# A recommendation tower: tables loaded whole, narrower first one-hots, layer 3 on four strips, longer gram pieces, a tenth table looked up by TensorE

**Profiler page.** The page is one execution under the profiler, slowest core; times in us unless marked ns, Lnnn a source line. Parts: engine busy times, 40 slices in busy tenths (PEclk is TensorE's granted clock), DMA queues, the critical chain, the costliest instruction groups (busy, mean ns, idle before and its releaser), DMA issues.

```text
span 376.9 us, 13094 instructions
## 1 busy us (share of the span) xinstructions
PE 339.3 (90%) x6036; PEld 301.0 (80%) x6036; DVE 229.0 (61%) x163; ACT 123.9 (33%) x233; POOL 262.4 (70%) x279
## 2 busy tenths in 40 slices
PE   0645688999899999999999999999999999999986
PEld 0545678898788978898898988898998888897775
DVE  1767996995476818775576919575674938620120
ACT  2244032154305431343314430533324430543332
POOL 5878777777777777777777777777777777776000
PEclk9968599999999999999999999999999999999999
DMA  7995942422413232232424142232424142212000
GB/s 187 249 258 159 260 132 56 125 58 51 143 53 91 85 106 87 57 123 56 142 53 124 52 138 57 56 122 57 143 52 125 52 142 53 58 49 59 2 4 2
DMA packets 16042, 36.54 MB, mean 97 GB/s; under 512 B 6156, under 2 KB 7829, under 8 KB 15988
## 3 DMA queue, kind: packets, MB, share of 16 engines
q0 software_dynamic: 8704, 17.84, 18.2%
q1 hardware_dynamic: 7284, 17.86, 15.4%
HBM read 35.67 MB, written 0.01 MB: 95 GB/s over the span
## 4 chain that ended last, share of the span: by engine, by line
PE 83%; DVE 6%; ACT 4%; DMA 3%; issue 2%; SPq 1%; ACTq 0%
PE look L278 20%; PE look L280 17%; PE gram L305 13%; PE ring L327 11%; PE ring L338 8%; PE ring L289 7%; DVE oh L599 5%; PE ring L325 5%; DMA shared<-table 3%; PE ring L346 2%; ACT shared L513 2%; PE ring L314 1%; DVE lower L606 1%; ACT eT L468 1%; ACT upper L527 1%
## 5 line engine op out<-in xcount | busy, mean ns | idle before, releaser
L251 POOL DMA_INDIRECT e<-table,idx x272 | 261.6, 962 | 84.1 <-issue 79.5
L599 DVE TENSOR_SCALAR oh<-ids_b,row_of 125x1280 fp32r<-125x1280 int32 (+2 forms) x136 | 188.9, 1441 | 30.8 <-PE look L280 23.0
L278 PE MATMUL look<-oh,upper 125*128 125x256 f32 x576 | 155.7, 305 | 27.0 <-DVE oh L599 26.1
L280 PE MATMUL look<-oh,lower 125*128 125x256 f32 x576 | 146.0, 288 | 0.0
L278 PEld LDWEIGHTS look<-oh,upper 125*128 125x128 f32 x576 | 113.0, 196 | 32.5 <-issue 28.7
L280 PEld LDWEIGHTS look<-oh,lower 125*128 125x128 f32 x576 | 113.2, 197 | 0.0
L613 DVE STREAM_TRANSPOSE z<-gram 128x864 f32<-128x864 f32 x16 | 30.9, 1934 | 87.6 <-PE gram L305 87.6
L481 ACT COPY eT<-ring 128x384 f32<-128x384 f32 (+1 forms) x80 | 46.7, 605 | 47.2 <-PE ring L289 47.2
L305 PEld LDWEIGHTS gram<-eT 128*32 128x32 f32 x4096 | 45.4, 110 | 19.7 <-issue 11.6
L305 PE MATMUL gram<-eT 128*32 128x27 f32 x4096 | 56.4, 195 | 3.0 <-issue 2.5
L327 PE MATMUL ring<-zT,w1zs 126*128 126x256 f32 (+1 forms) x216 | 47.5, 355 | 0.0
(11 more groups left out here) (19 smaller groups left out, 64.9 us busy)
## 6 DMA issues: line engine op xcount, KB each, us to landing
ids_b<-ids_small SPq DMA_DIRECT2D x15, 640.0 KB
e<-table,idx POOLq DMA_INDIRECT x272
shared<-table SPq DMA_DIRECT2D x9, 448.0 KB
bT<-bottom_t SPq DMA_DIRECT2D x8, 128.0 KB
w1zs<-w1z SPq DMA_DIRECT2D x1, 756.0 KB
shared<-w SPq DMA_DIRECT2D x1, 512.0 KB
shared<-table SPq DMA_DIRECT2D x9, 52.0 KB
ids_b<-ids_small SPq DMA_DIRECT2D x1, 384.0 KB
```

The lines of the kernel that those rows point to most:

```text
L251: nc.gpsimd.indirect_dma_start(out=e[:, t % 2, s, :], out_offset=None, in_=tables[s], in_offset=bass.IndirectOffsetOnAxis(ap=idx[:, t, s:s ...
L278: nc.tensor.matmul(dst, upper[:, BASE[j] + c, :], rows, start=c == 0 and a % 2 == 0, stop=False, skip_group_check=True)
L280: last = nc.tensor.matmul(dst, lower[:, BASE[j] + c, :], rows, start=False, stop=c == NC[j] - 1, skip_group_check=True)
L599: nc.vector.tensor_scalar(oh[:, at % NSLOT, w, 0:NP], ids_b[0:CH, n % NIDS, w, :], row_of[:, c:c + 1], None, ALU.is_equal).then_inc(s_oh, 1)
```

**Starting point.**

| what | before |
|---|---|
| time, median of 3 | 380.48 us |
| profiled execution: time / span | 378.7 / 376.9 us |
| TensorE matmul busy | 339.3 us, 90% |
| VectorE busy | 229.0 us, 61% |
| GpSimd busy, idle between gathers | 262.4 us, 79.5 us |
| ScalarE busy | 123.9 us, 33% |
| TensorE busy in 20 to 30, 30 to 40, 190 to 230 us | 4.83, 3.61, 39.76 us |
| granted clock there | 0.66, 0.79, 1.00 |
| DMA in 10 to 20, 20 to 30 us | 224, 271 GB/s; busy share 0.94, 0.97 |
| first grams on the chain | 54.94 us |
| gathers issued | 3.1 to 346.3 us |

**Task.**

```python
e = jnp.stack([tbl_0[ids[:, 0]], ..., tbl_25[ids[:, 25]]], axis=1)   # 2048 samples x 26 features x 128, fp32
all_emb = jnp.concatenate([bottom_output[:, None, :], e], axis=1)    # 27 features
z = jnp.einsum('bfd,bgd->bfg', all_emb, all_emb)[:, TRIU_I, TRIU_J]  # 351 pairs
h = jnp.concatenate([z, bottom_output], axis=1)                      # 479
h = jnp.maximum(h @ W_top1 + b_top1, 0.0)                            # 512
h = jnp.maximum(h @ W_top2 + b_top2, 0.0)                            # 256
y = h @ W_top3                                                       # 1
```

**Modification.** Tables are loaded whole, without staging slots, into one large buffer whose space the weights and the later layers take over. Pair 0's sets become (1,2), (3,4), (5,6), (7,8,9) in place of (0,1), (2,3,4), (5,6,7,8); one-hot slots go from 6 to 5. Layer 3's weight is padded to 32 columns and the samples are spread over four 32-row strips of PSUM. Grams run in pieces of 64 matmuls where some had 32. Table 6 (1250 rows, ten chunks) joins the tables on chip as number 0; in pairs 2, 4, 6 and 7 TensorE looks it up, in the others it is gathered.

```diff
-SMALL = [0, 4, 7, 9, 16, 17, 20, 21, 25]
+SMALL = [6, 0, 4, 7, 9, 16, 17, 20, 21, 25]
+TEN = [2, 4, 6, 7]
...
+    def rows(t, g):
+        return GROUP[g][1] - (g == GROUPS - 1 and t // 2 in TEN)
...
+    SETS = [[(1, 2), (3, 4), (5, 6), (7, 8, 9)]]
+    SETS += [[(0, 1, 2, 3, 4), (5, 6, 7, 8, 9)] if i in TEN else [(1, 2, 3, 4, 5), (6, 7, 8, 9)] for i in range(1, PAIRS)]
+    BANK0 = [[0, 1, 2, 0]] + [[0, 0]] * (PAIRS - 1)
-    NSLOT = 6
+    NSLOT = 5
...
             sp.dma_start(idx[:], ids).then_inc(s_idx, 16)
             load_ids(0, 0)
-            load_piece(0)
...
+            load_table(1)
+            load_table(2)
+            load_ids(0, 1)
+            load_table(3)
+            load_table(4)
+            load_ids(0, 2)
+            load_table(5)
             load_bottom(0)
+            load_table(6)
+            load_ids(0, 3)
+            load_table(7)
+            load_table(8)
+            load_table(9)
+            load_ids(1, 0)
+            load_bottom(1)
+            sp.wait_ge(s_split, WHEN[5] + 1)
+            load_table(0)
+            sp.wait_ge(s_split, NS - 1)
             sp.dma_start(w1zs[:], w1z.rearrange("m p n -> p m n")).then_inc(s_w, 16)
...
+                count = (samples.stop - samples.start) // SG
                 for c in range(C2):
-                    last = nc.tensor.matmul(dst[0:1, samples], w3s[:, c:c + 1], h2[:, c, samples],
-                                            start=c == 0, stop=c == C2 - 1)
+                    for s in range(SG):
+                        part = slice(samples.start + s * count, samples.start + (s + 1) * count)
+                        last = nc.tensor.matmul(dst[FP * s:FP * (s + 1), 0:count], w3s[:, c, :], h2[:, c, part],
+                                                start=c == 0, stop=c == C2 - 1, skip_group_check=True)
...
-                look_up(i + 1, 0, [2])
-                grams(2 * i + 1, [2])
-                look_up(i + 1, 0, [3])
-                grams(2 * i + 1, [3])
...
+                look_up(i + 1, 0, [2, 3])
+                grams(2 * i + 1, range(2, 4))
+                look_up(i + 1, 0, [4, 5])
+                grams(2 * i + 1, range(4, 6))
...
                     transposes(b, 2)
-                    grams(a, [6])
                     transposes(b, 3)
-                    grams(a, [7])
+                    grams(a, range(6, 8))
                     transposes(b, 4)
...
+            one_hot(0, 0, range(5))
             split(1)
-            one_hot(0, 0, range(6))
             split(2)
...
+            split(7)
+            split(8)
+            split(9)
+            one_hot(0, 3, range(8))
+            split(0)
             one_hot(1, 0, range(4))
             pairs(0)
```

More of the change, by code:

```diff
@@ L20, in dlrm_tower @@
     NT, NS = len(tables), len(small)
-    F = 1 + NT + NS
+    F = NT + NS
     FP = 32
@@ L27, in dlrm_tower, with rows_to @@
     GROUPS = len(GROUP)
+    def rows(t, g):
+        return GROUP[g][1] - (g == GROUPS - 1 and t // 2 in TEN)
+    def rows_to(t, g):
+        return sum(rows(u, g) for u in range(t % 2, t + 1, 2))
     SG = P // FP
@@ L36, in dlrm_tower @@
     BASE = [sum(NC[:j]) for j in range(NS + 1)]
[L37 to L42, removed]
-    NSLOT = 6
-    NIDS = 2
-    STAGE = 8
-    NST = 3
+    CMAX = max(NC)
+    K0 = NC[1]
+    assert NC == [CMAX] + [K0] * (NS - 1)
+    SETS = [[(1, 2), (3, 4), (5, 6), (7, 8, 9)]]
+    SETS += [[(0, 1, 2, 3, 4), (5, 6, 7, 8, 9)] if i in TEN else [(1, 2, 3, 4, 5), (6, 7, 8, 9)] for i in range(1, PAIRS)]
+    BANK0 = [[0, 1, 2, 0]] + [[0, 0]] * (PAIRS - 1)
+    EARLY = [[1 - len(s) % 2 if i else 0 for s in SETS[i]] for i in range(PAIRS)]
+    SW = 5
+    NSLOT = 5
     RB = 3
     assert sum(n for _, n in GROUP) == NT and F <= FP and 2 * NP == 512 and C1 == 4 and C2 == 2 and KF * KT == F
-    PIECES = [(j, c, min(STAGE, NC[j] - c)) for j in range(NS) for c in range(0, NC[j], STAGE)]
-    def pieces_to(j):
-        return sum(p[0] <= j for p in PIECES)
     SEQ = [(i, s) for i in range(PAIRS) for s in range(len(SETS[i]))]
@@ L101, in dlrm_tower @@
         bT = sb("bT", [P, 2, NP], fp32)
-        shared = sb("shared", [P, NST * STAGE * D], fp32)
-        stage = shared[0:CH].rearrange("p (n c d) -> p n c d", n=NST, c=STAGE)
+        shared = sb("shared", [P, (NS - 1) * K0 * D], fp32)
         upper = sb("upper", [CH, BASE[NS], D], fp32r)
@@ L108, in dlrm_tower @@
         row_of = sb("row_of", [CH, CMAX], fp32)
-        ids_b = sb("ids_b", [P, NIDS, SW, NP], i32)
+        ids_b = sb("ids_b", [P, 2 * SW, NP], i32)
         oh = sb("oh", [CH, NSLOT, SW, NP + 8], fp32r)
[L111 to L116, removed]
+        w3s = sb("w3s", [P, C2, FP], fp32)
         b1s = sb("b1s", [P, C1], fp32)
         b2s = sb("b2s", [P, C2], fp32)
[L119 to L124, removed]
+        sizes = [KT * N1, N1, C1 * N2, C1 * NP, C2 * NP, 2 * NP, KT * NP, 2 * F * O2, 2 * FP * F]
+        at = [sum(sizes[:n]) for n in range(len(sizes) + 1)]
+        assert at[-1] <= (NS - 1) * K0 * D and at[3] == 3 * K0 * D and CMAX * D <= 2 * K0 * D
+        w1zs = shared[0:KP, at[0]:at[1]].rearrange("p (m n) -> p m n", m=KT)
+        w1rs = shared[0:D, at[1]:at[2]]
+        w2s = shared[:, at[2]:at[3]].rearrange("p (c n) -> p c n", c=C1)
+        h1 = shared[:, at[3]:at[4]].rearrange("p (c b) -> p c b", c=C1)
+        h2 = shared[:, at[4]:at[5]].rearrange("p (c b) -> p c b", c=C2)
+        y = shared[:, at[5]:at[5] + 2 * NP // SG].rearrange("p (k b) -> p k b", k=2)
+        zT = shared[0:KP, at[6]:at[7]].rearrange("p (m b) -> p m b", m=KT)
+        zc = shared[:, at[7]:at[8]].rearrange("p (k n) -> p k n", k=2)
+        z = shared[:, at[8]:at[9]].rearrange("p (k n) -> p k n", k=2)
+        whole = [shared[0:CH, at[3]:at[3] + CMAX * D].rearrange("p (c d) -> p c d", d=D)]
+        whole += [shared[0:CH, j * K0 * D:(j + 1) * K0 * D].rearrange("p (c d) -> p c d", d=D) for j in range(NS - 1)]
+        WHEN = [NS - 1, *range(NS - 1)]
         gram = ctx.enter_context(nc.psum_tensor("gram", [P, 2, 512], fp32))
@@ L135, in dlrm_tower @@
         s_idx = sem("idx_loaded")
-        s_ids = [sem(f"small_ids_loaded{n}") for n in range(NIDS)]
-        s_tab = [sem(f"piece_loaded{n}") for n in range(NST)]
+        s_ids0 = [sem(f"first_ids_loaded{s}") for s in range(len(SETS[0]))]
+        s_ids = [sem(f"small_ids_loaded{s}") for s in range(2)]
+        s_tab = [sem(f"table_loaded{j}") for j in range(NS)]
         s_upper = sem("upper_parts")
-        s_split = sem("pieces_split")
+        s_split = sem("tables_split")
         s_bT = [sem(f"bottom_loaded{k}") for k in range(2)]
@@ L171, in copied, with ids_at @@
             return {"z": s_zc, "h2": s_h2c, "y": s_yc}[name[0]], name[1] + 1
+        def ids_at(i, s, w):
+            at = SW * s if i else SETS[0][s][0] - 1
+            return ids_b[:, at:at + w, :]
         flatT = eT[:].rearrange("p k b f -> p (k b) f")
@@ L179, in load_ids, with load_table @@
             def load_ids(i, s):
[L180 to L184, removed]
-                src = ids_small[i:i + 1, j:j + w, :].to_broadcast([P, w, NP])
[L186 to L194, removed]
+                if i == 1:
+                    sp.wait_ge(s_oh, chunks_to(0, 2 + s))
+                elif i:
+                    sp.wait_ge(s_oh, chunks_to(i - 1, s))
+                w = len(SETS[i][s]) + EARLY[i][s]
+                j = SETS[i][s][0] - EARLY[i][s]
+                src = ids_small[i:i + 1, j:j + w, :].to_broadcast([P, w, NP])
+                sp.dma_start(ids_at(i, s, w), src).then_inc(s_ids[s] if i else s_ids0[s], 16)
+            def load_table(j):
+                for c, n in ((0, K0), (K0, NC[j] - K0)):
+                    if n:
+                        src = small[j][c * CH:(c + n) * CH, :].rearrange("(p c) d -> p c d", p=CH)
+                        sp.dma_start(whole[j][0:112, c:c + n], src[0:112]).then_inc(s_tab[j], 16)
+                        sp.dma_start(whole[j][112:CH, c:c + n], src[112:CH]).then_inc(s_tab[j], 16)
             def load_bottom(i):
@@ L202, in store @@
                 sp.wait_ge(s_yc, n + 1)
-                sp.dma_start(out[at:at + samples, :].rearrange("b o -> o b"),
-                             y[:, n % 2, 0:samples]).then_inc(s_out[n % 2], 16)
+                sp.dma_start(out[at:at + samples, :].rearrange("(s b) o -> s (b o)", s=SG),
+                             y[0:P:FP, n % 2, 0:samples // SG]).then_inc(s_out[n % 2], 16)
             sp.dma_start(idx[:], ids).then_inc(s_idx, 16)
             load_ids(0, 0)
-            load_piece(0)
-            load_piece(1)
-            load_bottom(0)
[L211 to L217, removed]
+            load_table(1)
[5 more added lines that the diff above has]
+            load_table(5)
+            load_bottom(0)
+            load_table(6)
[8 more added lines that the diff above has]
+            sp.wait_ge(s_split, NS - 1)
             sp.dma_start(w1zs[:], w1z.rearrange("m p n -> p m n")).then_inc(s_w, 16)
```

(108 more changed lines are left out.)

**Forecast.** The prediction took the start, then TensorE's almost gapless work, to bound the kernel, with GpSimd's gathers staying ahead: 380.5 - 6.5 (start) - 0.2 (TensorE later), about 373.8 us, range 367.5 to 379.5.

**After the run.** Run time went up by 0.63%.

The kernel after takes 382.05 us (median of 22 runs, 379.49 to 384.88) against 379.74 us for the kernel before in 22 runs beside it (378.78 to 382.84). The ratio after to before is 1.0063, with a 95% interval of 1.0046 to 1.0081: slower by 0.6%, where 373.8 us was forecast. The profiled execution of the kernel after took 383.05 us with a span of 381.2 us, so its trace lies 4.3 us above that of before, where the medians lie 2.3 us apart: gaps between the two traces show somewhat more than the usual loss.

A forecast was written before the change was run, and what follows sets the result against it.

The forecast's parts named there:

- The start: Stretch before the first grams: ninth table lands near 33 us, one-hots end near 44.5 not 51.0; gain about 6.5 us.
- GpSimd drops eight gathers; with it, they stay ahead: GpSimd's gather stream: eight fewer gathers save about 10 us, so gathers stay ahead of their last transposes despite the 6.5 us lead.
- the sum: Whole kernel: 380.5 less 6.5 us at the start and 0.2 us on TensorE later, about 373.8 us.
- its way to slower: Start: more widely shared DMA ends it 2 us later, merging and strips return half of 8.8 us; about 386 us.
- TensorE's later work: TensorE after the start: 9.5 us more look-ups against fewer transposes, faster layer 3 and merged grams; about 0.2 us less.
- layer 3 on four strips: TensorE's layer 3: 1.02 us becomes about 0.27, saving 5.3 us over seven passes and 0.8 in the tail.
- merged grams: TensorE's grams: fewer interruptions save part of the 0.2 us extra on the first look-up after a gram; about 2.7 us.

**Why the prediction was wrong.**

**Main cause.** The kernel is slower because, from about 45 us to 99 us, GpSimd's gathers for the first four tiles decide when TensorE can go on, and the change relieves the gathers only from pair 2 on. Moving the tenth table's look-ups from pair 7 to pair 1, with no work added or taken away, brought 382.05 us down to 376.52 us, and the wait for tile 3 was gone; leaving four gathers out of the first four tiles gave 376.16 us as the median of four executions between 374.52 and 380.94. The trace of the kernel after shows the mechanism: three waits for gathers of tiles 1 and 3, 1.10, 1.08 and 3.51 us long, and look-up matmuls 0.21 us apart behind the last two in place of 0.12.

**The start: right.** The forecast had the first grams about 6.5 us earlier; they came 6.7 us earlier (48.12 against 54.86 us), and on the way forecast: the tables of the last set were split at 36.5 us and its one-hots done at 43.8, where 36 and 44.5 had been named.

**"GpSimd drops eight gathers; with it, they stay ahead": this step failed.** It looked at the end of the stream, where the last transposes need it, and took the eight gathers as slack for all of the kernel. But the lead of the start is had at 48 us, and the eight are taken out of pairs 2, 4, 6 and 7. By tile 3's last gather, the 68th, none has gone. That gather was issued at 95.03 us and landed at 99.0 us, while TensorE had been idle since 95.5 us. With VectorE held up at the start, so that the first grams came 7.9 us later, the kernel lost only 1.8 us: most of the lead was worth nothing.

**The stream was also later than before, which was not in the sum.** The 29th gather was issued at 46.34 us against 42.97 us, and the 68th at 95.03 against 91.67 us, 3.36 us late both times. Single gathers around 30 to 37 us and at 44 us took 2.06, 3.81 and 2.22 us in place of 0.94, where the kernel before has one such, 2.97 us at 31.75. The forecast named crowded DMA as its way to slower, with a time of 386 us (its terms add up to 386.7), and gave it little weight. Holding back the tenth table and the weights (2.1 MB) recovered 0.9 us of the stream and no time that could be told (381.31 us), so what crowds the gathers is not settled.

**A load that TensorE itself sets off fell on the awaited gathers.** The ids for pair 2 (640 KB) go out behind a wait of SyncE's queue for pair 0's layer 1 on TensorE. The issue of that load, in the kernel after and then in the kernel before (start us, us, engine, line, operation):

```profile
93.41 0.43 SPq L202 DMA_DIRECT2D ids_b<-ids_small  x1
```

```profile
95.75 0.43 SPq L186 DMA_DIRECT2D ids_b<-ids_small  x1
```

In the kernel after it went out while tile 3's last gathers were under way, and the DMA share was 0.81 to 1.04 from 94 to 96 us. In the kernel before, and with the look-ups moved to pair 1 (96.18 us), it went out 4 us behind the issue of the last of these gathers (91.67 and 92.11 us). So part of the 3.51 us may be this load and not the gathers' pace. No run moved the load alone, and its share is not shown.

**The clock was not in the sum either.** Over 95 to 105 us the granted clock was 0.66, and over 45 to 60 us 0.77; before, 1.00 and 0.97. Twenty look-up matmuls, from 99.95 to 104.21 us, took 4.26 us in place of 20 x 0.12 = 2.4: 1.9 us behind one wait of 3.5 us. The low stretch around 57 us began before the wait of 1.08 us: from 54 to 57.2 us the granted clock was 0.50, behind the wait of 1.10 us and a pause of 1.85 us in pair 0's grams that the profile puts down to issue. A granted clock of 0.50 is the level of 1.2 GHz, where 256 columns at one a cycle take 0.21 us; at 2.4 GHz they would take 0.107, and 0.12 was seen. The Trainium skill, page "TensorE: Matmul & The Clock Gate", section "Wait — 56ns, not 53.3ns?", has the start-to-start time at the lower level as columns over 1.2 GHz, 213 ns for 256 columns by an estimate from it; the trace agrees with 0.21 us.

**The account of the lost lead.** From first grams to pair 0's layer 2 the kernel goes from 6.7 us ahead to 2.2 us behind, 8.9 us. Two of the gather waits lie in this stretch, 1.08 and 3.51 us, 4.6 in sum; the one of 1.10 us came ahead of the first grams. The half clock cost 1.9 us in the look-ups after 99 us, 1.2 in those after 57 us (20 in 3.72 us in place of 2.53), 1.1 in the nine transposes ahead of these (2.09 us without the wait, in place of 0.96) and 0.4 in the three at 99.05. That is 9.2 us. The pause in pair 0's grams grew by 1.1 us (1.85 against 0.78), but one of 1.05 us that the kernel before had at 102.46 us is not there.

**TensorE's later work: right in kind, 1.7 us too low.** Here 80 more look-ups were set against eight transposes fewer, layer 3 on four strips and merged grams, and the forecast had it 0.2 us lower in sum. Layer 3 went from 1.02 to 0.43 us and not to 0.27, so seven passes give 4.1 us and not 5.3, and the two halves in the tail 0.5 us (0.60 to 0.33, 0.61 to 0.37) and not 0.8. The grams came out about as forecast, by an estimate: four periods, from pair 1's layer 2 to pair 5's, took 166.4 us before and 167.4 after, with 44 look-ups more (5.2 us), four transposes fewer (0.4) and four layer-3 passes (2.4), which leaves 1.4 us for the merged pieces, 0.36 a period against the 0.39 forecast. With 9.5 us of look-ups more, 0.9 us of transposes less, 4.6 us from layer 3 and 2.5 us from the grams (0.36 in each of seven), the sum is 1.5 us more. In the traces 2.1 us are lost from pair 0's layer 2 to the end.

**The tenth table by itself is a wash.** With it looked up in no pair the kernel took 381.99 us, as fast as with four: TensorE's 8.6 us less bought no time, since the chain then follows the gathers to 222.55 us. Where it is looked up counts: in pairs 1, 2, 4, 6 the same work took 376.52 us.

**What to carry to other kernels.**

When two engines run back to back side by side, speeding up one at the start only moves it against the other; compare the two streams at each hand-over, by the time of the n-th gather and the time its reader arrives, and not at the end alone. Relief for a paced stream has to be placed ahead of the hand-over that makes an engine wait: the same look-ups and the same number of gathers took 5.5 us less when pair 1 was relieved in place of pair 7. A wait of some microseconds on TensorE can cost more than its length, when the work after it runs at half the clock for a while: 1.9 us behind a wait of 3.5 here. And look for transfers that the faster engine sets off itself: they may fall on the data that it will need next.

**What the runs showed of the hardware that was not expected.**

A gather's busy time on GpSimd says nothing of when its data are there. It is busy for 0.94 us, but the gathers that TensorE waited for landed 3.98, 5.38 and 5.79 us after their issue (in the kernel after, with the tenth table and the weights loaded late, and with the tenth table looked up nowhere). In each of the three a 640 KB load of ids had been issued less than 2 us before or after that gather (at 93.41, 90.72 and 222.09 us). The Trainium skill, page "Perfetto Trace Analysis", section "DMA Instruction — SWDGE (GPSIMD)", says that the profiler's end there is the end of writing descriptors and not of moving data; the trace agrees that the data come later.

TensorE pauses in the middle of pair 0's 256 grams, at the same place in each trace, after the 177th or 178th recorded one, with no wait that the profile shows: 0.78 us before, 1.85 us after, 1.11 us with the tenth table and the weights loaded late, 3.38 us with the tenth table in pairs 1, 2, 4, 6. In all seven traces it ends 1.2 to 1.5 us after a 16 KB packet of the DMA queue called instruction has ended (51.47 and 52.85 us after, 53.82 and 55.32 us with the tenth table in pairs 1, 2, 4, 6). That would fit a TensorE that waits for its next instructions; no run tested it.

Four strips of 64 columns run together made layer 3 2.4 times faster (1.02 to 0.43 us) and not four times.
